# An expert layer's results: two tables written by plain scatters, summed by matmuls with the identity

### Which function is being tuned?

```python
top_p, top_i = jax.lax.top_k(probs, TOP_K)
...
slot = jnp.where(keep, sorted_exp * cap + within, N_EXP * cap)
padded_tokens = jnp.zeros((N_EXP * cap + 1, H), x.dtype).at[slot].set(x[tok_id])[:-1]
...
act = jax.nn.gelu(jnp.einsum('ech,ehf->ecf', exp_in, moe_w1), approximate=False)
exp_out = jnp.einsum('ecf,efh->ech', act, moe_w2).reshape(N_EXP * cap, H)
weighted = exp_out * padded_probs[:, None].astype(exp_out.dtype)
moe = jnp.zeros((N, H), exp_out.dtype).at[padded_ids].add(weighted)
return hidden_after_attn + moe.reshape(S, B, H)
```

### What was edited?

Each table row now has one writer. `sums` becomes two tables of 8192 rows, one for a token's first choice and one for its second; the row index is the token plus 8192 where the row is its first choice for this expert. The scatters write and do not add. GpSimd's wait at an expert's start and its small spacing instruction go. The loop over the 40 chunks is written out in full on every engine. Rows of empty slots go behind both tables, to rows that are no longer zeroed; the tables take 16 zeroing stores in place of 13. `combine` loads both tables, with four neighbouring tokens (2 KB) on one partition instead of one (512 bytes), and multiplies both tiles by the identity into the same PSUM sum, writing every fourth column of PSUM, so that the tokens stand in order.

```diff
--- before.py
+++ after.py
@@ -44,7 +44,7 @@
 G_RING = 4
 TILES = NT // P
 ROW = D + 4
-EMPTY = 5 * 8 * P
+EMPTY = 2 * NT + 5 * 8 * P
 Q = 4
 QC, QT = NCH // Q, TILES // Q
 
@@ -67,7 +67,7 @@
         "big": np.full((P, 1), BIG),
         "expert": np.tile(np.arange(NE) * 1.0, (P, 1)),
         "token": tile_token,
-        "empty": NT + (np.arange(5)[None, :, None] * 8 * P + p[:, None, None] * 8 + np.arange(8)[None, None, :]).reshape(P, 40),
+        "empty": 2 * NT + (np.arange(5)[None, :, None] * 8 * P + p[:, None, None] * 8 + np.arange(8)[None, None, :]).reshape(P, 40),
     }
     return {k: np.ascontiguousarray(v, dtype=np.float32) for k, v in t.items()}
 
@@ -785,7 +785,7 @@
             for k in range(n_rows):
                 sp.dma_start(rows[k], blank[:, k % 5, :, :].rearrange("p r d -> p (r d)")).then_inc(cleared, 16)
             sums = t["sums"].rearrange("(n p r) d -> n p r d", p=P, r=8)
-            n_sums = (NT + EMPTY) // (P * 8)
+            n_sums = 2 * NT // (P * 8)
             for k in range(n_sums):
                 sp.dma_start(sums[k], blank[:, 0, :, 0:D]).then_inc(cleared, 16)
             sp.wait_ge(cleared, 16 * (n_rows + n_sums))
@@ -1369,14 +1369,8 @@
 
 def expert_steps(eng, n, lag, per):
 
-    period = 2 * per
-    for t in range(period):
-        yield Chunk(t, t, n, True, per, 0)
-    with eng.Fori(1, n // period) as i:
-        for k in range(period):
-            yield Chunk(i * period + k, k, n, False, per, i)
-    for t in range(n, n + lag):
-        yield Chunk(t, t % period, n, True, per, t // period)
+    for t in range(n + lag):
+        yield Chunk(t, t % (2 * per), n, True, per, t // (2 * per))
 
 
 def experts(nc, t, sb, ps, sems, E):
@@ -1396,17 +1390,15 @@
         first, part, weight = (many(PER, f"e{n}", [P, 4]) for n in ("first", "part", "weight"))
         xT, yo = many(2, "exT", [P, CH]), many(2, "eyo", [P, 4, D])
         hid = many(2, "ehid", [P, 4, CH])
-        scrap = sb(st, "escrap", [P, 1])
         pX = [ps(st, f"e_pX{i}", [P, CH]) for i in range(2)]
         pH = ps(st, "e_pH", [P, 4, CH])
         pY = [ps(st, f"e_pY{i}", [P, 4, D]) for i in range(2)]
         w_in = sems(st, "e_w_in0", "e_w_in1")
         x_in = sems(st, *[f"e_x_in{i}" for i in range(PER)])
         added = sems(st, "e_added0", "e_added1")
-        (turned, xT_ready, hidden, active, made, y_ready, is_first, parts_made, weight_ready,
-         scrapped) = sems(
+        (turned, xT_ready, hidden, active, made, y_ready, is_first, parts_made, weight_ready) = sems(
             st, "e_turned", "e_xT_ready", "e_hidden", "e_active", "e_made", "e_y_ready", "e_is_first", "e_parts_made",
-            "e_weight_ready", "e_scrapped")
+            "e_weight_ready")
         src = t["slots"][0:SLOTS, :].rearrange("(c j p) d -> p c j d", p=P, j=4)
         ha = E.bufA[:].rearrange("p (b s) -> p s b", s=S)
         block = st.enter_context(nc.Block())
@@ -1483,8 +1475,8 @@
                     e1, wa, wb = xr[k][:, :, D + 3], xr[k][:, :, D + 1], xr[k][:, :, D + 2]
                     nc.vector.tensor_scalar(first[k][:], e1, E.const("expert")[:, bass.ds(c.expert(), 1)], None,
                                             ALU.is_equal).then_inc(is_first, 1)
-                    nc.vector.tensor_copy(token[k][:], xr[k][:, :, D])
                     dve.wait_ge(is_first, c.times(1, 1))
+                    nc.vector.scalar_tensor_tensor(token[k][:], first[k][:], float(NT), xr[k][:, :, D], ALU.mult, ALU.add)
                     nc.vector.tensor_tensor(part[k][:], first[k][:], wb, ALU.mult)
                     nc.vector.tensor_tensor(weight[k][:], first[k][:], wa, ALU.mult).then_inc(parts_made, 1)
                     dve.wait_ge(parts_made, c.times(2, 1))
@@ -1503,16 +1495,9 @@
             for s in expert_steps(pool, N, 2, PER):
                 if c := s.back(2):
                     pool.wait_ge(y_ready, c.times(1, 1))
-                    if c.seat() == 0:
-
-                        for k in range(2):
-                            wait(pool, added[k], c.before(k) * 64)
-
-                    wait(pool, scrapped, c.times(1, 0))
-                    nc.gpsimd.tensor_tensor(scrap[:], E.ident[:, 0:1], E.ident[:, 0:1], ALU.mult).then_inc(scrapped, 1)
                     for j in range(4):
                         pool.indirect_dma_start(t["sums"], bass.IndirectOffsetOnAxis(ap=token[c.seat()][:, j:j + 1], axis=0),
-                                                yo[c.par][:, j, :], None, compute_op=ALU.add).then_inc(added[c.par], 16)
+                                                yo[c.par][:, j, :], None).then_inc(added[c.par], 16)
             for k in range(2):
                 pool.wait_ge(added[k], 64 * (N // 2))
 
@@ -1528,24 +1513,27 @@
         stored = sems(st, *[f"c_stored{i}" for i in range(4)])
         (turned, o_ready) = sems(st, "c_turned", "c_o_ready")
         block = st.enter_context(nc.Block())
-        src = t["sums"][0:NT, :].rearrange("(n p) d -> p n d", p=P)
+        src = [t["sums"][k * NT:(k + 1) * NT, :].rearrange("(n p j) d -> p n (j d)", p=P, j=4) for k in range(2)]
+        held = (E.bufH, E.bufA)
 
         @block.sync
         def _(sp):
             for k in range(8):
-                n = 4 * PIECE
-                sp.dma_start(E.bufH[:, k * PIECE * CH:(k + 1) * PIECE * CH].rearrange("p (n d) -> p n d", d=D),
-                             src[:, k * n:(k + 1) * n, :]).then_inc(sums_in[k], 16)
+                for choice in range(2):
+                    sp.dma_start(held[choice][:, k * PIECE * CH:(k + 1) * PIECE * CH].rearrange("p (n x) -> p n x", x=4 * D),
+                                 src[choice][:, k * PIECE:(k + 1) * PIECE, :]).then_inc(sums_in[k], 16)
 
         @block.tensor
         def _(pe):
             for c in range(NCH):
                 if c % PIECE == 0:
-                    pe.wait_ge(sums_in[c // PIECE], 16)
+                    pe.wait_ge(sums_in[c // PIECE], 32)
                 wait(pe, o_ready, c - 3)
+                o = pm[c % 4][:].rearrange("p (q j) -> p j q", j=4)
                 for j in range(4):
-                    i = nc.tensor.transpose(pm[c % 4][:, j * P:(j + 1) * P], E.bufH[:, c * CH + j * P:c * CH + (j + 1) * P],
-                                            E.ident)
+                    at = slice(c * CH + j * P, c * CH + (j + 1) * P)
+                    nc.tensor.matmul(o[:, j, :], E.bufH[:, at], E.ident, start=True, stop=False)
+                    i = nc.tensor.matmul(o[:, j, :], E.bufA[:, at], E.ident, start=False, stop=True)
                 i.then_inc(turned, 1)
 
         @block.vector
```

### Where does the old version spend its time?

The page is one execution under the profiler, slowest core; times in us unless marked ns, Lnnn a source line. Parts: engine busy times, 40 slices in busy tenths (PEclk is TensorE's granted clock), DMA queues, the critical chain, the costliest instruction groups (busy, mean ns, idle before and its releaser), DMA issues. The chain is left out here.

```text
span 1559.3 us, 22341 instructions
## 1 busy us (share of the span) xinstructions
PE 1216.0 (78%) x8384; PEld 697.4 (45%) x8384; DVE 1062.5 (68%) x1757; ACT 846.3 (54%) x1146; POOL 777.1 (50%) x670
## 2 busy tenths in 40 slices
PE   5599999999999998866588887555105999999943
PEld 2243434343434333335455555544103777777632
DVE  5599999999999999969466676676301334343413
ACT  3788888888888876529755564433102333323310
POOL 6464646464645150222233232077772888887880
PEclk8799999999999999978679999555556999999985
DMA  6000000000000000029000000011113555555437
GB/s 251 0 1 0 1 0 1 1 0 0 0 0 1 0 0 0 0 109 335 12 3 3 3 4 2 1 49 54 53 54 98 81 83 83 80 81 75 52 33 221
DMA packets 80462, 71.23 MB, mean 46 GB/s; under 512 B 7760, under 2 KB 70640, under 8 KB 79984
## 3 DMA queue, kind: packets, MB, share of 16 engines
q1 hardware_dynamic: 50928, 46.62, 9.7%
q0 software_dynamic: 27136, 19.15, 8.8%
q10 hardware_dynamic: 2304, 4.20, 0.7%
HBM read 28.99 MB, written 40.96 MB: 45 GB/s over the span
## 5 line engine op out<-in xcount | busy, mean ns | idle before, releaser
L743 DVE TENSOR_TENSOR_SCAN g<-a,w 128x1024 f32<-128x1024 f32 x256 | 560.7, 2263 | 13.6 <-ACT a L476 13.0
L347 PE MATMUL yp<-g,diag_cb 128*128 128x512 f32 x1024 | 479.4, 606 | 41.5 <-DVE g L743 40.2
L476 ACT ACTIVATE a<-dt,A 128x1024 f32<-128x1024 f32 x256 | 287.5, 1147 | 107.3 <-DVE g L743 106.9
L347 PEld LDWEIGHTS yp<-g,diag_cb 128*128 128x128 f32 x1024 | 184.0, 190 | 326.0 <-issue 225.7
L1514 POOL DMA_INDIRECT sums<-eyo,etoken x160 | 250.9, 1568 | 46.3 <-issue 42.3
L1461 ACT ACTIVATE ehid<-e_pH 128x512 f32<-128x512 f32 x160 | 95.5, 597 | 213.9 <-PE e_pH L1443 213.9
L1477 DVE TENSOR_SCALAR eyo<-e_pY,eweight 128x128 f32<-128x128 f32 x160 | 45.1, 344 | 187.8 <-DMA sums<-eyo,etoken 134.0
L1326 POOL DMA_INDIRECT slots<-orows,oidx x128 | 123.0, 961 | 95.5 <-DVE oidx L1287 56.7
L577 POOL TENSOR_TENSOR u<-u,tap 128x1024 f32<-128x1024 f32 x42 | 99.1, 2360 | 129.3 <-ACT tap L427 125.4
L1450 PEld LDWEIGHTS e_pY<-w,ehid 128*128 128x128 f32 x1280 | 149.1, 192 | 19.3 <-issue 18.7
L1443 PE MATMUL e_pH<-exT,w 128*128 128x512 f32 x320 | 149.1, 610 | 6.4 <-DVE exT L1469 6.4
(11 more groups left out here) (203 smaller groups left out, 1857.0 us busy)
## 6 DMA issues: line engine op xcount, KB each, us to landing
slots<-blank SPq DMA_DIRECT2D x20, 528.0 KB, 5.7
exr<-slots SPq DMA_DIRECT2D x40, 264.0 KB, 3.0
sums<-blank SPq DMA_DIRECT2D x13, 512.0 KB, 6.8
w<-in_w SPq DMA_DIRECT2D x16, 256.0 KB, 3.4
bufH<-sums SPq DMA_DIRECT2D x8, 512.0 KB, 7.2
out<-cfo ACTq DMA_DIRECT2D x16, 256.0 KB, 3.8
bufH<-in_x SPq DMA_DIRECT2D x1, 3072.0 KB, 16.1
bufX<-in_xT SPq DMA_DIRECT2D x1, 3072.0 KB, 23.0
```

What stands on the lines that cost most here:

```text
L347: i = nc.tensor.matmul(yp[h][:, q * CH:(q + 1) * CH], E.diag_cb[:, h, n, :], g_[j % G_RING][:, q * CH:(q + 1) * CH], start=(n == 0), stop= ...
L476: nc.scalar.activation(a[j_ring(g, j)][:], dt[g % 2][:, h, :], ACT.Exp, scale=E.A[:, h, n:n + 1]).then_inc(decay_ready, 1)
L743: nc.vector.tensor_tensor_scan(g_[j % G_RING][:], a[j_ring(g, j)][:], w[:], 0.0, ALU.mult, ALU.add).then_inc(scanned, 1)
```

### How fast was the old version?

| | us |
|---|---|
| time, median of 3 runs (1563.32 to 1566.04) | 1564.17 |
| the profiled execution, its own time | 1561.2 |
| its span | 1559.3 |
| mean granted TensorE clock, share of full | 0.878 |
| experts' first to last TensorE work | 1190 to 1500.5 |
| TensorE busy in 1310 to 1350 / 1350 to 1390 / 1390 to 1430 / 1430 to 1470 | 39.76 / 37.23 / 39.61 / 37.02 of 40 |
| granted clock in 1230 to 1350 | 1.00 |
| VectorE waiting for scatters before it writes `eyo` | 134.0 |
| first load of the combine to the end of the span | 1529.9 to 1559.3 |
| zeroing transfers in `norm_mid` end / the stage ends, about | 741 / 760 |

### What happened to the run time?

Faster: a run takes 1.1% less time than it did.

The kernel after takes 1546.8 us (median of 4, 1544.49 to 1547.64) against 1563.7 us of the kernel before on the same chip: a ratio of 0.989, with a 95% interval of 0.987 to 0.9909, so 14 to 20 us faster. 1555 us had been forecast. The profiled execution's span went from 1559.3 to 1545.2 us.

What follows compares the result with a forecast made beforehand. GpSimd's adding scatters, at TensorE's own pace of about 7.5 us a chunk, bound the expert stage with TensorE, then the combine follows: 1564.2 - 21 (expert stage) + 12 (combine) = 1555 us, range 1543 to 1568.

Steps and rivals of the forecast that it cites:

- The tail shrinks by 17 us: End of expert stage, TensorE's last product to the combine's first load: 12 to 13 us in place of 29.
- TensorE alone sets the pace afterwards, and gains 4 us of 6 us idle: Expert stage: plain scatters take 5.0 us a chunk, so TensorE sets the pace and regains 4 of some 6 us idle.
- The combine becomes 12 us longer, by TensorE's 256 instructions: Combine: 128 fp32 matmuls, 256 instructions, take 30 us at full clock; it lasts 41 to 42 us instead of 29.4.
- the 5 and 4 forecast: Combine: 5 us to the first pair of pieces, 4 us for the last VectorE pass and store.
- the figure that the prediction had worked out and set beside: Combine: loads and stores take 33 us of all DMA engines, at the stores' cost.
- The three zeroing stores cost nothing: Zeroing of the tables: three additional stores lie beside longer arithmetic and cost nothing.
- VectorE's waits for old scatters vanish, off the path: Expert stage: VectorE's waits for old scatters should vanish, off the path; no separate gain counted.
- The other side: half the clock through the whole combine, or slow writing to every fourth PSUM word: Combine: either makes 256 instructions take 60 us, kernel about 1585 us; chance of a slower kernel 0.14.

### Why was the prediction right in direction and range, and too small?

The main cause of the 17 us: before, GpSimd issued adding scatters at 1.57 + 0.30 us, 7.5 us for a chunk of which TensorE makes one in 7.4 (7.44 us in the steady run), and in addition had to stand at each expert's first chunk until all additions had landed, 15.3 us more than usual over seven times. With no slack it could not make good what it lost, fell behind, held up VectorE through the two `yo` buffers and TensorE through VectorE, and ended 23 us after TensorE. With plain scatters into two tables the expert stage, up to the first load of the combine, went from 344.6 to 317.5 us. Of these 27 us the longer combine took 10 back, and 3 were lost ahead of the experts. The loss takes both: with the scatters adding again but no drains and no spacing instruction the stage took 322.2 us, and with drains and spacing put back and plain scatters 317.0 us. Either half of the change alone gives over four fifths of the 27 us.

- *The tail shrinks by 17 us.* Right: from 29.4 to 13.4 us, 16 us.
- *TensorE alone sets the pace afterwards, and gains 4 us of 6 us idle.* The mechanism was right and the term too small: TensorE's part became 11.1 us shorter. This is the step that failed. Its explicit waits for `exT` and `eyo` had been 6.9 us and all went, not 4 of them. The rest was hidden in its busy time, 305.4 us of the stage before and 301.3 after. 3.0 us of that are in the first product (149.1 us before, 146.1 after), and 1.8 of these behind a single gap, where the granted clock was 0.50 in 1380 to 1382 us and eight instructions took 5.39 us in place of 3.60. And the prediction took GpSimd's pace as 7.5 us a chunk, TensorE's own; with the drains it was 318.5 / 40 = 8.0 us, and TensorE was held close to it (315.2 / 40 = 7.9). The idle time of the fast engine was read where the drains of the slow one had to be added up.
- *The combine becomes 12 us longer, by TensorE's 256 instructions.* Measured 9.9 us (29.4 to 39.3), and 10.5 us in the kernel that had only the new tables and combine. The start was 5.1 us and the end 3.4 us, near the 5 and 4 forecast; TensorE took 30.8 us and not 32 to 33. What was missing is that the transfers are a limit of the same height: 12.6 MB in about 33 us of all engines, the figure that the prediction had worked out and set beside. With the second table's products left out the combine stayed at 39.5 us, in one run. So TensorE's work set the end in this kernel, but half as many products gave nothing.
- *The three zeroing stores cost nothing.* Right: the expert stage began at 1185.0 us in the kernel that had those stores without the loop written out, and at 1185.3 before.
- *VectorE's waits for old scatters vanish, off the path.* They vanished, all 134 us, but not all of them were off the path: six times VectorE copied `exT` late behind such a wait, and TensorE stood 6.4 us for it. These are the waits by which the delay reached TensorE.
- *The other side: half the clock through the whole combine, or slow writing to every fourth PSUM word.* It did not come. The granted clock was 0.50 until about 1515 us and 1.00 from there to the end, and from 1515 to 1542 us TensorE worked off 239 instructions, 0.112 us each, against 0.117 us in the experts' second product, which writes PSUM in order.
- The forecast gain came out 8 us too small: 6 us by the expert stage (27.1 measured, 21 forecast) and 2 by the combine. The profiled executions also show 3 us lost ahead of the expert stage, which nothing had forecast; their spans differ by 14.1 us, the medians by 17.

Writing the loop over the chunks out was no part of the gain: the kernel after with the loop put back took 1543.6 us against 1546.8, and the kernel before with the loop written out 1564.95 against 1562.5.

### What carries over to other kernels?

When a queue-issuing engine needs as long for a round as the main engine, every drain in it is paid (here seven, 15.3 us) and shows up elsewhere, as waits of its producers and as a tail; add its drains to its pace before calling it hidden. Give each row one writer and add the tables on TensorE later, if the second table costs less (here 10 us for 4.2 MB) than the drains and the dear scatters (27 us). Measure the other limit of a stage before making its bound cheaper: here TensorE and the transfers limited the combine at the same height.

### What did the runs show of the hardware?

- An adding scatter of 128 rows of 512 bytes occupied GpSimd for 1.55 to 1.57 us and landed 3.3 us after issue (median), a plain one 0.96 us and 2.2 us. The Trainium skill, in Perfetto Trace Analysis, DMA Instruction — SWDGE (GPSIMD), says that the profiler ends such an instruction when its descriptors are made, not when the data has moved. The traces agree: the plain scatter's record is 0.96 us long, and the data land 2.2 us after its start.
- The new combine moved about 400 GB/s of loads and stores together for 29 us on this one core (362 to 415 in the slices of the kernel with both products). The Trainium skill, in DMA: Bandwidth & Descriptors, Where 436 GB/s comes from, states about 358 GB/s as the HBM limit of one core, half of what a stack gives two; these runs, of one core, went over it, so the measurement decides.
- The kernels with the loop written out began the middle norm 1.5 to 5.5 us later (687.7, 689.2, 689.7, 689.8 and 691.2 us) than those with the loop (685.7, 685.9 and 686.2 us), although the scan ahead of it is the same code. A part of it may lie in the first microseconds. Kernel before, then after, TensorE in the scan's start:

```profile
22.23 1.98 PE L327 MATMUL fp<-bufH,wi 128*128 128x512 f32 x4 [1.21 <-ACT xin L406]
```
```profile
22.44 3.78 PE L327 MATMUL fp<-bufH,wi 128*128 128x512 f32 x4 [1.21 <-ACT xin L406]
```

The same four instructions take 1.98 and 3.78 us, though the granted clock reads 1.00 in both from 22 to 26 us. But the kernel after with its scatters adding again had the fast form here and began the middle norm at 689.2 us all the same. Why the longer program starts worse stays open.
